# Graph network with two residual layer norms: the sorted rows' stores move from GpSimd to SyncE, between its loads

**Profiler page.** One profiled execution on the slowest core, in us unless ns is written; L12 is line 12 of the kernel. 1 busy time (PEld: TensorE's weight loads), 2 busy tenths in 40 slices (PEclk: granted clock), 3 DMA queues, 4 the chain that ended last, 5 costly groups with the idle time before them and its releaser, 6 DMA issues. The chain is left out here.

```text
span 1839.7 us, 21047 instructions
## 1 busy us (share of the span) xinstructions
PE 1059.5 (58%) x4207; PEld 853.2 (46%) x4207; DVE 1367.7 (74%) x2252; ACT 666.7 (36%) x1430; POOL 1199.6 (65%) x1301
## 2 busy tenths in 40 slices
PE   0111557667666776676667666622566666666663
PEld 0010335445444554454445544521566666666663
DVE  9468666776677667766776677654799999999897
ACT  0000135555555555555555555420122222222222
POOL 0002677777777777777777777617777777777750
PEclk9999997665665656666655666565555555555555
DMA  5564456445544554455445544533677777777773
GB/s 111 159 260 175 160 152 207 137 142 153 165 136 141 156 164 136 141 158 162 136 142 159 160 139 144 182 108 73 164 192 203 195 189 194 199 195 193 189 177 94
DMA packets 226118, 296.38 MB, mean 161 GB/s; under 512 B 146667, under 2 KB 146963, under 8 KB 225772
## 3 DMA queue, kind: packets, MB, share of 16 engines
q1 hardware_dynamic: 118847, 174.20, 30.3%
q0 software_dynamic: 42336, 54.31, 13.8%
q10 hardware_dynamic: 64788, 66.40, 11.0%
HBM read 157.73 MB, written 137.01 MB: 160 GB/s over the span
## 5 line engine op out<-in xcount | busy, mean ns | idle before, releaser
L655 POOL DMA_INDIRECT ring<-edge_pairs,pair_idx x392 | 377.8, 964 | 176.3 <-issue 117.9
L655 POOL DMA_INDIRECT ring<-xw_table,dst_idx x392 | 373.1, 952 | 156.9 <-issue 115.0
L659 POOL DMA_INDIRECT delta_table<-ring,row_idx x392 | 384.7, 981 | 131.6 <-issue 114.2
L1046 PE MATMUL wide<-feats,w 96*128 96x512 f32 x196 | 192.0, 1081 | 267.7 <-DVE feats L1344 267.7
L787 ACT ACTIVATE wide<-pair_tile,xneg 128x64 f32<-128x64 f32 x720 | 178.3, 299 | 211.5 <-DVE xneg L1359 205.7
L1111 PE MATMUL wide<-pair_tile 128*128 128x64 f32 x800 | 177.2, 423 | 118.3 <-DVE pair_tile L1547 118.3
L1111 PEld LDWEIGHTS wide<-pair_tile 128*128 128x128 f32 x800 | 172.5, 332 | 124.0 <-DVE pair_tile L1547 124.0
L1111 PE MATMUL feat_banks<-pair_tile 128*128 128x64 f32 x768 | 170.1, 423 | 103.2 <-DVE pair_tile L1547 103.2
L1053 PEld LDWEIGHTS p_rows<-w,hidden_ring 128*128 128x128 f32 x784 | 193.0, 330 | 50.6 <-issue 50.6
L1111 PEld LDWEIGHTS feat_banks<-pair_tile 128*128 128x128 f32 x768 | 165.6, 332 | 107.7 <-DVE pair_tile L1547 107.7
L1046 PEld LDWEIGHTS wide<-feats,w 96*128 96x128 f32 x196 | 46.0, 292 | 352.9 <-DVE feats L1344 352.9
(11 more groups left out here) (251 smaller groups left out, 1709.6 us busy)
## 6 DMA issues: line engine op xcount, KB each, us to landing
delta_table<-c_tile SPq DMA_DIRECT2D x49, 512.0 KB, 2.7
pair_tile<-delta_table SPq DMA_DIRECT2D x49, 512.0 KB, 5.7
x_table<-pair_tile ACTq DMA_DIRECT2D x49, 512.0 KB, 4.6
pair_tile<-x_table SPq DMA_DIRECT2D x49, 512.0 KB
pair_tile<-in_x SPq DMA_DIRECT2D x48, 512.0 KB, 4.5
xw_table<-pair_tile SPq DMA_DIRECT2D x44, 512.0 KB, 2.8
pair_tile<-edge_rows SPq DMA_DIRECT2D x441, 32.5 KB
edge_rows<-ring POOLq DMA_DIRECT2D x49, 260.0 KB
```

The costliest lines, as they stand in the source:

```text
L655: pool.indirect_dma_start(out=target, out_offset=None, in_=table, in_offset=bass.IndirectOffsetOnAxis(ap=at, axis=0)).then_inc(ready, 16)
L659: pool.indirect_dma_start(out=table, in_=source, in_offset=None, out_offset=bass.IndirectOffsetOnAxis(ap=at, axis=0)).then_inc(ready, 16)
L1046: pe.matmul(hid_p, w1[:], feats[n][:], start=True, stop=True).then_inc(hid_psum, 1)
```

**Timings so far.**

| what | value |
|---|---|
| median of 3 runs | 1846.34 us |
| profiled execution, its own time | 1841.47 us |
| span of its trace | 1839.7 us |
| VectorE busy | 1367.7 us (74%) |
| GpSimd busy | 1199.6 us (65%) |
| TensorE matmul busy | 1059.5 us (58%) |
| ScalarE busy | 666.7 us (36%) |
| 1500 to 1600 us (layer 1), of 100 us: VectorE / GpSimd / TensorE / ScalarE | 91.15 / 77.72 / 63.80 / 23.90 us |
| same stretch: granted TensorE clock, DMA share | 0.50, 0.74 |

**Task.**

```python
# layer 0: edges summed, averaged and maxed by their source node, then a small MLP
h = concat([seg_sum(edge_attr, src), seg_max(edge_attr, src), seg_mean(edge_attr, src), u[batch]], axis=1)
x = layernorm(x + (relu(h @ W1 + b1) @ W2 + b2))
# layer 1: neighbours' rows summed by source node
aggr = segment_sum(x[dst], src, num_segments=100000)
x = layernorm(x + relu(aggr @ W.T + b))
```

**Patch.** SyncE now stores the filled ring buffers. For each step `s` it stores buffer `s`, waits until that store has landed, and then issues the loads of tile `s - 1`, if the new table `behind` allows it; tiles that need more rows than that are loaded after all the stores. GpSimd only gathers. ScalarE's waits on `need` stay. Ahead of the open tiles, VectorE waits for `x1_ready` (the last regular tile scaled) where it waited for the stores of `x1`; the wait for those stores moves into `left_tile`, to the scaling that overwrites `x1`.

```diff
+            def l1_keep(s):
+                sp.wait_ge(l1_gathered[s % RN], 16 * STEP_CHUNKS * (s // RN + 1))
+                sp.wait_ge(coded, s + 1)
+                if s >= 1:
+                    sp.wait_ge(rows_out, 16 * s)
+                sp.dma_start(edge_rows[s * STEP_ROWS:(s + 1) * STEP_ROWS, :].rearrange("(n p t) w -> p n (t w)", n=PER, p=P),
+                             near[s % RN].rearrange("p n t w -> p n (t w)")).then_inc(rows_out, 16)
+
+            def l1_loads(t):
                 if t >= 2:
                     sp.wait_ge(g_psum, 2 * (t - 1))
-                stored = sp.value_load(need[0:1, t:t + 1], min_val=16, max_val=16 * STEPS)
-                sp.wait_ge(rows_out, stored)
-                sp.sem_inc(sp_stands, 1)
                 for first in range(0, SP_WINDOWS, BATCH):
                     firsts = [first_row(sp, t, c) for c in range(first, first + BATCH)]
                     for k, row in enumerate(firsts):
...
                 if t >= 2:
                     sp.wait_ge(z_ready, t - 1)
                 sp.dma_start(x1_in[t % 2], x1_table[tile_rows(t), :].rearrange("(p c) f -> p c f", p=P)).then_inc(x1_back[t % 2], 16)
-                if t == 2:
+
+            sp.wait_ge(need_ready, 2)
+            for s in range(STEPS):
+                l1_keep(s)
+                t = s + 1 - SOON
+                if t >= 0:
+                    sp.wait_ge(rows_out, 16 * (s + 1))
+                    later = sp.value_load(behind[0:1, t:t + 1], min_val=0, max_val=1)
+                    with sp.If(later < 1):
+                        l1_loads(t)
+                    with sp.Else():
+                        sp.sem_inc(sp_stands, 1)
...
+            sp.wait_ge(rows_out, 16 * STEPS)
+            for t in range(STEPS):
+                later = sp.value_load(behind[0:1, t:t + 1], min_val=0, max_val=1)
+                with sp.If(later > 0):
+                    l1_loads(t)
+                with sp.Else():
+                    sp.sem_inc(sp_stands, 1)
...
# GpSimd
             for s in range(STEPS):
                 l1_gather(s)
-                if s < AT_ONCE:
-                    l1_keep(s)
-                elif s > AT_ONCE:
-                    l1_keep(s - 1)
-            l1_keep(STEPS - 1)
...
# VectorE
                 dve.wait_ge(left_out, (i + 1) * 16)
+                dve.wait_ge(x1_out, 16 * TURNED)
                 dve.wait_ge(x_turned, i + TURNED)
                 dve.tensor_tensor(x1, y, rows_b(yrstd), ALU.mult).then_inc(left_dve, 1)
 
-            dve.wait_ge(x1_out, 16 * (PLAN - FIRST))
+            dve.wait_ge(x1_ready, TURNED)
...
+            dve.wait_ge(need_ready, 1)
+            then(dve.scalar_tensor_tensor(out=over[:], in0=lanes_f[0:1, 0:STEPS], scalar=-16.0, in1=need[:],
+                                          op0=ALU.mult, op1=ALU.add))
+            then(dve.tensor_scalar(over[:], over[:], 16.0 * SOON, None, ALU.is_gt))
+            then(dve.memset(over[:, STEPS + 1 - SOON:STEPS], 1.0))
+            then(dve.tensor_tensor_scan(over_any[:], one[0:1, 0:1].broadcast_to([1, STEPS]), over[:], 0.0, ALU.mult, ALU.max))
+            dve.tensor_copy(behind[:], over_any[:]).then_inc(need_ready, 1)
```

More of the change, by code:

```diff
@@ L60 @@
 AHEAD = 4
-AT_ONCE = 2
 STEPS = GROUPS // PER
@@ L101 @@
 BATCH = 3
+SOON = 2
 ACT_WINDOWS = TROWS - SP_WINDOWS
@@ L208, in gnn_kernel @@
         need_s = sb("need_s", [1, STEPS], I32)
+        over = sb("over", [1, STEPS])
+        over_any = sb("over_any", [1, STEPS])
+        behind = sb("behind", [1, STEPS], I32)
         visit_i = sb("visit_i", [P, BCOLS], I32)
@@ L584, in _ @@
             sp.dma_start(starts[:], starts_d.unsqueeze(0)).then_inc(starts_in, 16)
-            sp.wait_ge(need_ready, 1)
-            for t in range(STEPS):
+            def l1_keep(s):
[6 more added lines that the diff above has]
+            def l1_loads(t):
                 if t >= 2:
                     sp.wait_ge(g_psum, 2 * (t - 1))
-                stored = sp.value_load(need[0:1, t:t + 1], min_val=16, max_val=16 * STEPS)
-                sp.wait_ge(rows_out, stored)
-                sp.sem_inc(sp_stands, 1)
                 for first in range(0, SP_WINDOWS, BATCH):
@@ L599, in _ @@
                 sp.dma_start(x1_in[t % 2], x1_table[tile_rows(t), :].rearrange("(p c) f -> p c f", p=P)).then_inc(x1_back[t % 2], 16)
-                if t == 2:
+            sp.wait_ge(need_ready, 2)
[9 more added lines that the diff above has]
+                        sp.sem_inc(sp_stands, 1)
+                if s == SOON:
                     sp.wait_ge(counted, 1)
                     sp.dma_start(block_rows[:, 1].unsqueeze(0), before_b, allow_slow_non_contiguous=True).then_inc(before_out, 16)
+            sp.wait_ge(rows_out, 16 * STEPS)
[5 more added lines that the diff above has]
+                    sp.sem_inc(sp_stands, 1)
             sp.wait_ge(visits_ready, 1)
```

**Forecast.** Layer 1's rounds were to be bound by SyncE's store and landing wait, with ScalarE caught too: 14.4 us, 3.6 more on 47 tiles. 1846 + 169 - 17 gave about 1998 us; predicted 1990 us, 8 in 10 between 1900 and 2065.

**Effect.** New time over old: 1.108, so slower.

The changed kernel takes 2049.76 us (median of 4 runs, 2044.77 to 2051.25) against 1849.33 us measured beside it: ratio 1.108, 95% interval [1.1045, 1.1115]. It is slower by 200 us.

The account below looks back on a forecast made before the run.

Parts of the forecast that it names:

- GpSimd's relief: Layer 1: the change takes 0.68 us per step from GpSimd, which alone isn't what a tile waits for.
- SyncE's round: Layer 1: 6.0 us from x1 load to the store's landing, then 2.1 and 6.2 us, together 14.3 us a round.
- ScalarE's wait: Layer 1: its windows need a store SyncE issues late; first window at about 6.4 us, round 14.9 us where that holds.
- a 512 KB load just ahead: Layer 1, SyncE's queue: store issued behind it lands 6.0 us after the x1 load's start, between 3.6 and 9.
- the sum: Whole kernel: 1846 + 169 - 17, about 1998 us.
- The gain at the head: Start of layer 1: store 3 leaves earlier, GpSimd's first steps are shorter, open tiles load earlier; together -17 us.
- The way to the other side: Layer 1: the landing fits SyncE's 2.1 us idle time, about 1830 us; chance of over 1% faster 0.05.

**Why the prediction was right in its direction and its main mechanism, and too low in its sum.**

**The outcome and its cause.** The change made the kernel 200 us slower, 1849 to 2050 us. Two things did that. In each of the 49 rounds of layer 1 SyncE issues a store and stands until it has landed, 5.1 us later, before it may load the next tile's rows (a round is the time from one tile's load of its `x1_table` rows, the x1 load, to the next tile's); ScalarE, whose window loads stand in order between its activations, meets the same fresh store. The round grew from 10.95 to 14.79 us, +165 us between the x1 loads of tiles 3 and 46. With the store still on SyncE but only the previous one waited for, the round was 11.74 us; with the stores put back on GpSimd it was 11.12 us. And after the last store SyncE scans 49 table entries, 0.89 us each, for tiles left over, before it loads the last tile: without 48 of them the stretch from the x1 load of tile 46 to the end fell from 101.0 to 58.4 us (54.8 in the kernel before).

**That GpSimd's relief brings nothing to the round was right.** The prediction said that the 0.68 us per step taken from GpSimd isn't what a tile waits for. GpSimd's steps fell to 10.1 us (gathers of two steps start at 1299.50 and 1309.58 us), and then it stood still, 153 us in all, for ring buffers that SyncE emptied once per 14.8 us.

**SyncE's round was right within half a microsecond.** Predicted 14.3 us for SyncE alone, from 6.0 us between x1 load and the store's landing. With the stores one step further ahead, so that only SyncE still waited for the fresh one, the round was 13.88 us. In the changed kernel the 6.0 us were 5.7 us (0.63 + 5.1).

**ScalarE's wait was right too.** Predicted: its first window 6.4 us behind the x1 load, a round of 14.9 us. Measured: 6.3 us and 14.8 us. Its weight was off: the prediction let it hold for most tiles and took 14.4 us as the mean, 3.6 us more than before. It holds in all the rounds between tiles 3 and 46 (the window leaves 5.3 to 7.2 us behind the x1 load), and the round is 3.84 us longer. The total came out close all the same, because the prediction counted 47 such tiles: +169 us, where +165 us were measured between tiles 3 and 46.

**That a 512 KB load just ahead lengthens the store's landing was right; that the shared queue does it was not shown.** Issued ahead of the x1 load the store landed after 3.8 us instead of 5.1, about a quarter less, and the kernel took 1960 us. But with the stores back on GpSimd, in another queue, one that started 0.6 us behind an x1 load still took 5.12 us, and those 3.4 us or more behind one took 3.33 to 3.57 us. The Trainium skill, "DMA: Bandwidth & Descriptors", section "Queues, rings and completion order", says that on each DMA engine the descriptors of one issuing engine's ring are consumed in ring order. The 1.3 us fit that, but the 5.12 us in another queue show that something beside the queue's order slows such a store.

**The step that failed is the sum: it left out the scan at the end.** The prediction had the terms of the loop and none for the walk through the table after it: 42.6 us by the run without it, a fifth of the loss and most of the 52 us by which the sum of 1998 us was too low. (It then gave 1990 us, 8 us under its own sum, for no stated reason.) The loop over 49 entries stood in the diff, unrolled, with a register load and a branch each. A hint was in the trace before: SyncE spent 2.1 us on register loads ahead of its first window, so such instructions are not free. The Trainium skill, "Advanced Engine Details and Errata", section "Control Flow Timing", puts a compare-and-branch at about 108 ns; the trace is of that order for the branch itself (0.04 us and 0.12 us behind it), but an entry of the scan costs eight times the 108 ns, because the register load and the other side's instructions belong to it.

**The gain at the head was put too high.** Predicted -17 us; measured -8.1 us up to the x1 load of tile 3. The loads of the tiles that the edge steps leave open do go out sooner, 1.5 us behind the start of the last scaling instead of 8.4 us. But they then take longer (9.2 us in the chain, against 4.7 us from 1200.12 to 1204.85 us before), and the first gather comes only 1.9 us sooner when measured from the last scatter (46.4 us against 48.3). The store of step 3 does leave sooner (1275.8 us against 1288.5), but it lands after 7.7 us, behind two other DMAs of SyncE, so that of its 12.6 us a lead of 7.1 us is left at the next store (1292.2 us against 1299.3).

**The way to the other side did not come.** The prediction gave a small chance that the landing fits into SyncE's 2.1 us of idle time, at about 1830 us. It did not fit: 5.1 us came in, and the wait for the residual sum only shrank to 1 us.

**What to carry to other kernels.**

An engine that issues in order turns the landing of a DMA it waits for into its own time. Before a store is moved to an engine with "a fifth of idle time", add the whole time to landing, in its new place in the queue, to that engine's round, and ask which other in-order engine waits for the same store; if one step more of distance is to be had, wait for the previous store, not for the one just issued (here 11.7 us instead of 14.8 us a round).

A loop over a table of exceptions costs as much when no exception is there: count its entries times a register load and a branch (0.89 us each here), and see whether it stands between the last regular item and the end.

**What the runs showed of the hardware that was not expected.**

- A pass through one `if` on a value in SBUF costs SyncE 0.89 us on average even where nothing is to be done in it: 0.27 us and 0.15 us of register instructions, and the rest in small gaps.
- Register loads are usually 0.27 us on SyncE and ScalarE, but in some kernels the first of a group took about 1 us. With the store on SyncE and only the previous one waited for, ScalarE's first load of a start row took up to 1.13 us from 1400 to 1700 us (median 0.28); in the changed kernel the longest was 0.30 us. Its first window left 2.9 to 3.2 us behind the x1 load between tiles 3 and 46, where it was 2.3 us before. At 0.7 us a round this is most of the 0.8 us that this variant's rounds stay above the kernel before. The Trainium skill, "DMA: Bandwidth & Descriptors", section "Latency and other measured facts", gives about 600 ns as the least for such a load; the measured 0.27 us is under that, and it is the measurement that holds here. What slows the load in one kernel and not in another wasn't tried and stays open.
- The same 260 KB store landed after 3.8 us when issued ahead of the 512 KB x1 load and 5.1 us behind it in the same queue (4.5 us when issued behind it one step further ahead). From GpSimd's own queue it took 3.33 to 3.57 us with the x1 load 3.4 us or more ahead, and 4.81 and 5.12 us within 1 us of one: being in another queue did not make the store faster just behind a large load.
